# Two-block transformer kernel on one core: attention scores over 97 or 128 rows, and a schedule of projections, maxima and query transfers moved by a step

### What does this kernel compute?

```python
def _L0_attn_ref(x, Wc_down, Wq_up, Wkv_up, Wc_proj):   # N_HEAD = 16, HEAD_DIM = 8
    latent = x @ Wc_down
    q = (latent @ Wq_up).reshape(Bsz, Tlen, N_HEAD, HEAD_DIM)
    kv = latent @ Wkv_up
    k, v = (kv[..., :HEAD_DIM], kv[..., HEAD_DIM:])      # one key and value head for all 16
    att = jnp.einsum('bthd,bsd->bhts', q, k) * scale
    att = jnp.where(causal[None, None], att, -jnp.inf)
    att = jax.nn.softmax(att, axis=-1)
    y = jnp.einsum('bhts,bsd->bthd', att, v).reshape(Bsz, Tlen, C)
    return y @ Wc_proj

h = _layernorm(x, axis=-1) * (1 + ca) + sa
x = x + ga * _L0_attn_ref(h, ...)
# then a routed feed-forward with 8 experts, then a windowed attention block and its feed-forward
```

### Which lines change?

The limit rows move from rows 75 to 106 of K and Q to rows 96 to 127, and DVE clears the rows 64 to 95 of each Q buffer once. A scores matmul now contracts 97 rows (128 on the diagonal block) where it contracted 75 (107), and the constants matmul contracts 128 rows where it contracted 1. The projections hT, k, q, v go from steps 1 to 4 to steps 0 to 3. The maxima start two steps before the end of a pass instead of one, and end at step 6 instead of step 7, so that the transpose `m`, its stores and its loads go from step 7 to step 6. ScalarE copies q out of PSUM once in f32, which frees the bank, and the bf16 parts are made from that copy. SyncE issues the stores of q at step 3 and its loads at step 4. The limit rows of the three buffers are loaded at three places, each with its own semaphore.

```diff
--- before.py
+++ after.py
@@ -41,7 +41,7 @@
 NPR = PARTS * PARTS * DH
 KM = NPR + PARTS
 QW = 32
-KQ = KM + QW
+KF = P - QW + 1
 QB = 3
 NSTEP = 10
 STEPS = [(g, i) for g in range(NT) for i in range(g + 1)]
@@ -66,11 +66,13 @@
 
 GROUPS = max_groups()
 NGRP = len(GROUPS)
-HEAD_STEPS, BODY_STEPS = 1, 8
+HEAD_STEPS, BODY_STEPS = 2, 7
 
 SLOTS = 4
 MX_REST = 2
 NRING = 3
+LIMIT_ROWS = [(-2, 1), (-2, 7), (-1, 2)]
+QIN = 16 * 2 * PARTS
 
 
 def spread_groups():
@@ -116,8 +118,8 @@
 
 
 
-MISC0 = {1: [("hT", 2)], 2: [("k", 2)], 3: [("q", 2)], 4: [("v", 2)], 6: [("h2", -2)],
-         7: [("lg", -2), ("m", 1)], 8: [("pj", -1)]}
+MISC0 = {0: [("hT", 2)], 1: [("k", 2)], 2: [("q", 2)], 3: [("v", 2)], 6: [("h2", -2), ("m", 1)],
+         7: [("lg", -2)], 8: [("pj", -1)]}
 LEAD, TAIL = 2, 1
 MIDDLE = 2
 LB = NB - 1
@@ -243,7 +245,7 @@
     w1 = sbm("w1", [P, NE, DI])
     w2 = sbm("w2", [P, NE, NC_DI, D])
     b1T = sbm("b1T", [P, NE, NC_DI])
-    KC = sb0("KC", [PARTS + QW, T], BF16)
+    KC = sb0("KC", [P - NPR, T], BF16)
     QC = sb0("QC", [QW, T], BF16)
     maskQ = sb0("maskQ", [P, QW], BF16)
     cT = sb0("cT", [P, 2, NB])
@@ -302,7 +304,8 @@
     s_w, s_wqkv, s_wrest = sem("weights_loaded"), sem("qkv_weights_loaded"), sem("other_weights_loaded")
     s_eye, s_modT = sem("masks_ready"), sem("mod_columns_done")
     s_mq = sem("block_mask_ready")
-    s_kc = sem("limit_rows_loaded")
+    s_qz = sem("zero_rows_cleared")
+    s_kc = [sem(f"limit_rows_loaded{i}") for i in range(QB)]
     s_lw = sem("late_weights_loaded")
     s_phase = sem("phase_done")
     s_downT, s_downT_cp, s_fold, s_fold_cp = (sem("w_down_transposed"), sem("w_down_copied"), sem("w_folded"),
@@ -401,7 +404,6 @@
             g, i = STEPS[s]
             if b == 0 and s == 0 and half == 0:
                 pe.wait_ge(s_modR, 2)
-                pe.wait_ge(s_kc, 32 * QB)
             if s == 0 and half == 0:
                 pe.wait_ge(DS[f"m_in{b % 2}"], 48 * (b // 2 + 1))
             t2 = 2 * (NSTEP * b + s) + half
@@ -414,10 +416,10 @@
                     o = QW * kt
                     out_ = ps_s[half][o:o + QW, 512 * c:512 * c + 512]
                     if i == g and kt > j:
-                        last = nc.tensor.matmul(out_, maskT[0:1, QW:2 * QW], bc(identb[0:1, 0:1], [1, 512]),
+                        last = nc.tensor.matmul(out_, maskT[:, QW:2 * QW], bc(identb[:, 0:1], [P, 512]),
                                                 start=True, stop=True, tile_position=(0, o))
                     else:
-                        r = KQ if i == g and kt == j else KM
+                        r = P if i == g and kt == j else KF
                         last = nc.tensor.matmul(out_, k_[0:r, P * i + o:P * i + o + QW],
                                                 q_[0:r, :, P * g + QW * j:P * g + QW * j + QW],
                                                 start=True, stop=True, tile_position=(0, o))
@@ -447,7 +449,9 @@
                 G = NGRP * b + k
                 w = QW * (j + 1)
                 if k == 0:
-                    pe.wait_ge(DS[f"q_in{b % 2}"], 96 * (b // 2 + 1))
+                    pe.wait_ge(DS[f"q_in{b % 2}"], QIN * (b // 2 + 1))
+                    if b < QB:
+                        pe.wait_ge(s_kc[b], 32)
                 if G == 0:
                     pe.wait_ge(s_mq, 1)
                 acquire(("max", G))
@@ -605,7 +609,10 @@
                 full((kind, b))
                 if b >= 1:
                     act.wait_ge(DS[f"q_st{(b - 1) % 2}"], 16 * PARTS * ((b - 1) // 2 + 1))
-                nc.scalar.activation(qs[:, 0, :], m[:, :], ACT.Copy).then_inc(S["q1_rdy"], 1)
+                    act.wait_ge(S["q3_rdy"], b)
+                nc.scalar.activation(qr[:, :], m[:, :], ACT.Copy).then_inc(S["misc_free"], 1)
+                act.wait_ge(S["misc_free"], M0.full((kind, b)))
+                nc.scalar.activation(qs[:, 0, :], qr[:, :], ACT.Copy).then_inc(S["q1_rdy"], 1)
             elif kind == "k":
                 full((kind, b))
                 if b >= 1:
@@ -660,6 +667,9 @@
         def lk(ins):
             link(dve, s_dve, ins)
 
+        def clear(q):
+            nc.vector.memset(q[P - 2 * QW:P - QW, :, :].rearrange("r h q -> r (h q)").bitcast(F32), 0.0).then_inc(s_qz, 1)
+
         nc.vector.memset(neghalf[:, :], -0.5)
         nc.vector.memset(zrow[:, :], 0.0)
         for v in VE[1:]:
@@ -723,10 +733,7 @@
             m = ring[R0.place[kind, b]]
             if kind == "q":
                 dve.wait_ge(S["q1_rdy"], b + 1)
-                if b >= 1:
-                    dve.wait_ge(S["q3_rdy"], b)
-                nc.vector.tensor_tensor(qr[:, :], m[:, :], qs[:, 0, :], ALU.subtract).then_inc(S["misc_free"], 1)
-                free((kind, b))
+                lk(nc.vector.tensor_tensor(qr[:, :], qr[:, :], qs[:, 0, :], ALU.subtract))
                 nc.vector.tensor_copy(qs[:, 1, :], qr[:, :]).then_inc(S["q2_rdy"], 1)
             elif kind == "k":
                 dve.wait_ge(S["k1_rdy"], b + 1)
@@ -855,11 +862,12 @@
                                                 ring[R0.place["max", G]][:, 0:len(cs) * w].rearrange("p (x w) -> p x w", w=w),
                                                 AX_X, ALU.max).then_inc(S["red_done"], 1)
                 b = n + 2 if n == -LEAD and s == 0 else n + 3
-                if 0 <= b < NB and (s == 9 or b == 0):
+                if 0 <= b < NB and (s == 8 or b == 0):
                     dve.wait_ge(s_x[min(b, 2)], 16 if b < 2 else 16 * (NB - 2))
                     norm_stats(X[:, NT * b:NT * b + NT, :], stat, mv[b % 2], S["mv_rdy"])
                     if b == 0:
                         modulation_columns()
+                        clear(Q[0])
                 b = n - 2
                 if 0 <= b < LB - 1 and s == 0:
                     dve.wait_ge(S["misc_free"], M0.full(("pj", b)))
@@ -916,7 +924,9 @@
                     last_gates(1)
                 if n == -2 and s == 5:
                     block_mask()
+                    clear(Q[1])
                     modulation_rows()
+                    clear(Q[2])
                 b = n - 2
                 if 0 <= b < LB - 2 and s == 9:
                     gates(b, 0, NT, tab).then_inc(S["tab_rdy"], 1)
@@ -939,7 +949,7 @@
         lk(nc.gpsimd.memset(KC[:, :], 0.0))
         lk(nc.gpsimd.affine_select(out=KC[:, :].rearrange("r (a x) -> r a x", x=QW),
                                    in_=KC[:, :].rearrange("r (a x) -> r a x", x=QW), compare_op=ALU.not_equal, fill=-BIG,
-                                   base=-PARTS, pattern=[[0, NQB], [-1, QW]], channel_multiplier=1))
+                                   base=NPR + 1 - KF, pattern=[[0, NQB], [-1, QW]], channel_multiplier=1))
         lk(nc.gpsimd.memset(KC[0:PARTS, :], -1.0))
         lk(nc.gpsimd.memset(QC[:, :], 1.0))
         lk(nc.gpsimd.affine_select(out=QC[:, :].rearrange("r (a x) -> r a x", x=QW),
@@ -989,10 +999,10 @@
                         lk(nc.gpsimd.affine_select(out=onehot[:, :, :], in_=onehot[:, :, :], compare_op=ALU.not_equal, fill=1.0,
                                                    base=0, pattern=[[-1, NB], [0, P]], channel_multiplier=1))
                 b = n + 2
-                if 0 <= b < NB and s == 2:
+                if 0 <= b < NB and s == 1:
                     pool.wait_ge(S["k2_rdy"], b + 1)
                     nc.gpsimd.tensor_tensor(ks[:, 2, :], kr[:, :], ks[:, 1, :], ALU.subtract).then_inc(S["k3_rdy"], 1)
-                if 0 <= b < NB and s == 3:
+                if 0 <= b < NB and s == 2:
                     pool.wait_ge(S["q2_rdy"], b + 1)
                     nc.gpsimd.tensor_tensor(qs[:, 2, :], qr[:, :], qs[:, 1, :], ALU.subtract).then_inc(S["q3_rdy"], 1)
                 b = n - 2
@@ -1086,11 +1096,21 @@
                     sp.dma_start(r.rearrange("h (a q) -> (h a) q", q=64), rc[:, :]).then_inc(DS["r_st"], 16)
                     sp.wait_ge(DS["r_st"], 16 * (b + 1))
                     sp.dma_start(rl[:, :], bass.AP(r.tensor, 0, [[T, NH], [0, DH], [1, T]])).then_inc(DS["rl_in"], 16)
-                if n == -1 and s == 0:
+                if (n, s) in LIMIT_ROWS:
+                    i = LIMIT_ROWS.index((n, s))
                     sp.wait_ge(s_eye, 1)
-                    for i in range(QB):
-                        sp.dma_start(K[i][NPR:KQ, :], KC[:, :]).then_inc(s_kc, 16)
-                        sp.dma_start(Q[i][KM:KQ, :, :], bc(QC[:, :].unsqueeze(1), [QW, NH, T])).then_inc(s_kc, 16)
+                    sp.dma_start(K[i][NPR:P, :], KC[:, :]).then_inc(s_kc[i], 16)
+                    sp.dma_start(Q[i][P - QW:P, :, :], bc(QC[:, :].unsqueeze(1), [QW, NH, T])).then_inc(s_kc[i], 16)
+                b = n + 2
+                if 0 <= b < NB and s == 4:
+                    par = b % 2
+                    sp.wait_ge(DS[f"q_st{par}"], 48 * (b // 2 + 1))
+                    if b < QB:
+                        sp.wait_ge(s_qz, b + 1)
+                    for c in range(PARTS):
```

(16 more changed lines are left out.)

### What does the profiler show before the change?

The page is one execution under the profiler, slowest core; times in us unless marked ns, Lnnn a source line. Parts: engine busy times, 40 slices in busy tenths (PEclk is TensorE's granted clock), DMA queues, the critical chain, the costliest instruction groups (busy, mean ns, idle before and its releaser), DMA issues.

```text
span 952.7 us, 22934 instructions
## 1 busy us (share of the span) xinstructions
PE 801.5 (84%) x9158; PEld 405.7 (43%) x9158; DVE 553.2 (58%) x1503; ACT 449.8 (47%) x726; POOL 399.6 (42%) x531
## 2 busy tenths in 40 slices
PE   4577988898989899988688999988985778999887
PEld 3223333334343334424334444443433445666555
DVE  2574656656666565715577533330248758888875
ACT  1003545435454455655232433333324858888663
POOL 5101012323232230321000688878755569886423
PEclk9656979869797788989599998887995989999999
DMA  5730343244344123122300133333330011111111
GB/s 138 132 71 9 89 131 86 52 97 139 95 79 97 47 71 90 44 56 74 115 0 1 48 43 45 45 43 44 33 44 23 6 26 26 24 35 24 24 28 34
DMA packets 73838, 54.98 MB, mean 58 GB/s; under 512 B 23677, under 2 KB 66734, under 8 KB 73134
## 3 DMA queue, kind: packets, MB, share of 16 engines
q1 hardware_dynamic: 63878, 45.96, 19.8%
q0 software_dynamic: 9856, 7.58, 6.1%
HBM read 31.76 MB, written 18.23 MB: 52 GB/s over the span
## 4 chain that ended last, share of the span: by engine, by line
PE 49%; DVE 15%; POOL 12%; DMA 9%; issue 7%; ACT 3%; SPq 3%; POOLq 1%; DVEq 0%; ACTq 0%
POOL d_acc L1354 7%; PE bank L458 7%; PE ps_s L421 7%; PE bank L437 7%; DVE MX L854 3%; PE b1ps L2048 3%; PE ps_s L417 3%; DMA Q<-d_m 3%; PE b1ps L2059 3%; POOL XG L1344 3%; DMA d_m<-ms 2%; PE ps_o L1558 2%; PE b1ps L2072 2%; PE ps_h L1546 2%; DVE R L1450 1%
## 5 line engine op out<-in xcount | busy, mean ns | idle before, releaser
L854 DVE TENSOR_REDUCE MX<-bank 128x1 f32<-128x320 f32 (+13 forms) x352 | 185.7, 565 | 120.3 <-PE bank L465 119.4
L639 ACT ACTIVATE PR<-ps_s 128x1024 f32<-128x1024 f32 x160 | 160.4, 1023 | 169.5 <-PE ps_s L417 98.3
L458 PE MATMUL bank<-K,Q 72*32 72x32 bf16 (+15 forms) x2048 | 128.7, 330 | 31.7 <-DMA Q<-d_q 15.3
L421 PE MATMUL ps_s<-Q,K 75*32 75x512 bf16 (+1 forms) x1088 | 118.1, 423 | 16.2 <-DMA Q<-d_m 16.1
L458 PEld LDWEIGHTS bank<-K,Q 72*32 72x32 bf16 x2048 | 51.3, 109 | 113.4 <-issue 34.1
L437 PE MATMUL bank<-PR,VE 128*32 128x512 f32 x640 | 97.9, 693 | 0.0
L1354 POOL DMA_INDIRECT d_acc<-Y,idx x56 | 87.6, 1565 | 20.4 <-issue 16.5
L1558 PE MATMUL ps_o<-H,w 128*128 128x512 f32 x176 | 89.6, 660 | 0.0
L1344 POOL DMA_INDIRECT XG<-d_tab,idx x56 | 53.8, 961 | 78.6 <-DVE idx L1459 62.1
L1678 ACT ACTIVATE H<-ps_h,b1T 128x512 f32<-128x512 f32 x88 | 60.4, 687 | 42.3 <-PE ps_h L1546 39.9
L465 PE MATMUL bank<-maskQ,identb 128*32 128x32 bf16 (+3 forms) x1408 | 74.6, 207 | 0.0
(11 more groups left out here) (344 smaller groups left out, 1403.3 us busy)
## 6 DMA issues: line engine op xcount, KB each, us to landing
Q<-d_q SPq DMA_DIRECT2D x24, 384.0 KB
d_q<-qs SPq DMA_DIRECT2D x24, 128.0 KB, 2.4
X<-L_attn_x SPq DMA_DIRECT2D x8, 256.0 KB, 4.9
w<-L_ffn_W SPq DMA_DIRECT2D x8, 256.0 KB, 4.0
d_acc<-zrow SPq DMA_DIRECT2D x1, 2048.0 KB, 9.5
w<-L_ffn_W SPq DMA_DIRECT2D x1, 2048.0 KB, 9.6
AC<-d_acc SPq DMA_DIRECT2D x8, 256.0 KB, 2.9
d_y<-ysb SPq DMA_DIRECT2D x112, 18.0 KB
```

The lines of the kernel that those rows point to most:

```text
L421: last = nc.tensor.matmul(out_, k_[0:r, P * i + o:P * i + o + QW], q_[0:r, :, P * g + QW * j:P * g + QW * j + QW], start=True, stop=True, ...
L458: nc.tensor.matmul(mx[o:o + QW, x * w:(x + 1) * w], Q[b % QB][0:NPR, 4 * c + hh, QW * j:QW * j + QW], K[b % QB][0:NPR, 0:w], start=(x == 0 ...
L639: nc.scalar.activation(by_head.rearrange("p h (c x) -> p c h x", x=QW), ps_s[half][:, :].rearrange("p (c h x) -> p c h x", c=2, x=QW), ACT ...
L854: nc.vector.tensor_reduce(MX[b % 2][:, c:c + len(cs)], ring[R0.place["max", G]][:, 0:len(cs) * w].rearrange("p (x w) -> p x w", w=w), AX_X ...
```

### What were the times without the change?

| what | value |
|---|---|
| median of 3 runs | 953.27 us (951.02 to 957.5) |
| profiled execution, its own time | 954.41 us |
| profiled execution, span | 952.7 us |
| mean granted TensorE clock | 0.875 |
| PE busy in the span | 801.5 us (84%) |
| DVE / ACT / POOL busy | 553.2 / 449.8 / 399.6 us |
| scores matmuls (L421) / constants matmuls (L417) | x1088 / x192 |
| maxima matmuls (L458) | x2048 |

### Faster or slower?

The kernel now needs 4.0% less time.

The changed kernel takes 916.87 us (median of 4 runs, 912.31 to 918.57) against 954.14 us (median of 4, 951.02 to 957.5) for the kernel before. The ratio is 0.9601, with a 95% interval of 0.9553 to 0.965. That is 37 us less.

A forecast was written before the change was run, and what follows sets the result against it. PE was taken to bound the attention stage, busy 42.79 of 47 us a pass. Terms 40 + 15 + 5 + 4 = 64 us, less 14, gave about 50 us gained: 903 us, range 878 to 926.

The forecast's parts named there:

- The rounds close, about 40 us.: Diagonal steps of attention: with 128-row constants, two rounds a half, saving about 1.3 us a step, about 40 us in all.
- From 75 to 97 rows costs and brings nothing.: Scores matmuls of the attention stage: contracting 97 rows instead of 75 should by itself cost and bring nothing.
- The wait for the maxima's DMA goes, 15 us, and half of the wait for the q bank, 5 us.: PE's waits: maxima ending a step earlier remove nearly all of 16.1 us; one ACT copy of q halves 10.1 us.
- 4 us from the first queries' load.: Before the first scores: the first queries' load, no longer beside all limit rows, should gain 4 us.
- I take off 14 us for work that is no longer there to hide DVE and the ring.: Attention steps: a shorter step leaves less work to hide DVE's reductions and the ring's turns, 14 us off the gain.
- If fewer stalls lift the clock, up to 25 us more.: Passes with some 9 us at clock 0.50: fewer stalls may lift it, up to 25 us more; chance one in three.
- The way to slower that the prediction named: Denser schedule makes PE wait for DVE, clock at 0.50 twice as long, about 965 us; chance of slower 0.02.

### Why was the prediction right, and where it missed?

**The main cause.** The matmul that fills the blocks above the diagonal with a constant contracted 1 row, between scores matmuls of 75 or 107 rows in the other column strips of the array. Such neighbours did not run at once: on a diagonal step the matmuls went in seven rounds (groups that start together), with starts 0.32 us apart. With the constants matmul over 128 rows, and nothing else changed, the seven rounds became four, the two of each half about 0.21 us apart, and the kernel took 912.7 us against 955.5 us, the whole gain of the change (916.9 us). With that matmul over 64 rows the gaps stayed and the kernel took 943.6 us; over 72 rows they were gone and it took 918.4 us, both against 950.5 us for the kernel before beside them.

**"The rounds close, about 40 us."** Right in mechanism, and near in size. From 64 to 128 rows of the constants matmul, at almost the same clock in the attention stage (0.92 and 0.91), PE's busy time fell by 35.8 us; from 1 to 72 rows, at 0.86 and 0.87, it fell by 43.9 us. The Trainium skill, TensorE: Matmul & The Clock Gate, Part 3 on packing small matmuls, says that matmuls at different tile positions run concurrently in the array. This case's trace agrees where the neighbours took the same number of rows or all more than 64 (three of 1 row took 0.39 us together, 107 and 128 rows started 0.01 us apart), and differs where one took 1 or 64 rows and its neighbour 75 or 107 (starts 0.31 to 0.33 us apart).

**"From 75 to 97 rows costs and brings nothing."** No gain: with the whole row part and the old schedule the kernel took 920.8 us, against 912.7 us with the constants matmul alone. A small cost is not excluded, as the runs of the first spread from 909 to 927 us; its two lower runs average 913.5 us. The Trainium skill, on the same page under Why this matters for your kernels, holds that a single matmul of 32 rows takes the same time as one of 128; the trace agrees within 2%, with 377 ns the median of a scores matmul of 97 or 128 rows and 379 ns of one with 75 or 107, and 385 ns the median of a constants matmul of 1 row and 378 ns of one with 128. No run here has one of 32.

**"The wait for the maxima's DMA goes, 15 us, and half of the wait for the q bank, 5 us."** (The q bank is the PSUM bank that the projection q has to leave before maxima can use it.) This is the step that failed. The waits named did go, from 16.1 to 2.9 us and from 10.1 to 0.7 us, but their time did not. The maxima that end a step earlier also start a step earlier, and in a pass that the closed rounds had made shorter PE then stood before the queries' DMA: 19.9 us in 6 waits within the attention stage where it had been 3.8 us in 1. In one middle pass PE was ready for those maxima 7.4 us after the load of the queries was issued, and they started after 10.5 us; before, they had started 14.1 us after the issue, without a wait. With the maxima's schedule alone put back the kernel took 915.6 us, the same, and the scores waited 22.5 us for the maxima's DMA in the middle passes instead. The wait for the PSUM bank that DVE empties of `v` went from 0.9 to 7.1 us. The waits for the q bank stayed at 10.1 us with the constants matmul alone changed, and that kernel was as fast. The prediction looked only at when the maxima are wanted, and not at when their operands land. With the constants matmul at 1 row the schedule did pay: alone it took the kernel from 955.5 to 943.8 us, with 6.4 us of waits for the queries in the stage. Next to the closed rounds, with their shorter pass, it added nothing that the runs show: 912.7 us without it, 916.9 us with it.

**"4 us from the first queries' load."** Missed, though the load did land sooner. Its first user starts at 35.21 us, where before it was 37.68 us:

```profile
37.68 0.30 PE L458 MATMUL bank<-K,Q 72*32 72x32 bf16 x16 [8.84 <-DMA Q<-d_q]
```
```profile
35.21 0.30 PE L462 MATMUL bank<-K,Q 72*32 72x32 bf16 x16 [7.84 <-DMA Q<-d_q]
...
34.33 3.47 DVE L671 MEMSET Q<- 32x4096 f32 x1 [0.91 <-issue]
...
38.18 0.62 PE L462 MATMUL bank<-K,Q 72*32 72x128 bf16 x16 [1.82 <-DVE MX L861]
```

But DVE clears the rows of a query buffer in 3.47 us, up to 37.80 us, and only then makes the first row maxima; PE waits for it after three groups, and starts the fourth at 38.18 us, where before it was 38.62 us. So the clearing, which is a part of the change, took 2.0 of these 2.5 us back, and the first scores matmul starts at 78.4 us instead of 79.0 us.

**"I take off 14 us for work that is no longer there to hide DVE and the ring."** Near: closing the rounds alone raised PE's idle time in the stage by 12.2 us, and the whole change by 13.7 us.

**"If fewer stalls lift the clock, up to 25 us more."** For these 25 us the forecast gave no sum; its 9 us a pass at 0.50 fit the mean of 0.89 over a pass of 47 us. The clock did rise: the mean granted clock of the attention stage went from 0.86 to 0.92 in the profiled runs, and over whole executions from a median of 0.880 (seven of the kernel before) to one of 0.890 (four of the changed one). It did not rise through fewer stalls, as PE's idle time in the stage grew. A straight line through the runs of the kernel before gives 4 us less for 0.01 more of mean clock over seven of them, and 8 us over thirteen on another chip. By this estimate 4 to 8 us of the 37 us go with the clock. At the same clock the rounds remain: on one chip 909.1 us with the constants matmul over 72 rows and 937.4 us with 64, both at 0.902; across two chips 913 to 915 us with 128 rows and 943 to 945 us with 64, at 0.895. So some 30 us are the rounds, net of the waits that they uncovered. What raised the clock was not isolated. The way to slower that the prediction named, twice as long at the lower clock, did not come.

**What was not forecast.** In the profiled run of the changed kernel PE stood for 7.57 us in the routed feed-forward, far behind the change. It went on 0.05 us after ScalarE had written the tile that its next matmul reads, and ScalarE had itself stood for 3.47 and 2.34 us for something that the profile does not name. At the same two instructions of the run with the constants matmul alone it stood for 0.75 and 0.25 us. So part of what the stage gained (44.8 us) was lost there, and the span gained 37.5 us. Whether this comes with every execution, and what held ScalarE, stays open.

**The sum.** It came out within its range in part by luck. The forecast was 64 us less 14 us, and 37 us were measured. Without the 20 us for waits and the 4 us for the lead-in, which did not come, its own terms leave 26 us, near the size of what closing the rounds gave: 23.6 us of the stage from the profiled run with 64 rows to that with 128, and some 30 us for the kernel at the same mean clock. The other 4 to 8 us, by the estimate above, are the clock, which was no term of the sum.

### What carries over to other kernels?

Where matmuls of different column strips should run at once, look at the starts in the timeline when their numbers of contracted rows differ much: padding a 1-row matmul with rows that add zero lengthened it by nothing here and gave the whole gain. Before you move a consumer earlier to remove the wait behind it, look at when its own operands land: a wait that a DMA ends moves with the schedule. And compare a gain with runs at the same granted clock, since one program here took 941.8 us at a mean clock of 0.891 and 963.9 us at 0.867.

### What did the runs show of the hardware?

Matmuls in neighbouring column strips with 512 columns started within 0.01 us of each other when they contracted 72 and 107, 72 and 75, 75 and 128, or 97 and 128 rows, and 0.31 to 0.33 us apart when one contracted 1 or 64 rows and the other 75 or 107. For such neighbours the border lies between 64 and 72 rows. Matmuls of the same small height did run at once: three of 1 row or of 64 rows took 0.39 us together. One matmul's own duration hardly depends on its rows: the median of the constants matmul is 385 ns with 1 row, 387 ns with 64, and 381 ns with 72 and with 128, where nothing else was changed.
